# Two layer normalisations of the first layer moved from VectorE to ScalarE, with a shift made on GpSimd

### What does this kernel compute?

```
def _layernorm(x, axis=-1, eps=1e-05):
    m = jnp.mean(x, axis=axis, keepdims=True)
    v = jnp.var(x, axis=axis, keepdims=True)
    return (x - m) / jnp.sqrt(v + eps)

x = x + tanh(g_xattn[0]) * L0_xattn(_layernorm(x), ctx)   # windowed attention, 8 heads, window 16
x = x + tanh(g_ffn[0])   * L0_ffn(_layernorm(x))          # 16 experts, top 2, and a shared expert
x = x + tanh(g_xattn[1]) * L1_xattn(_layernorm(x), ctx, ctx)
x = x + tanh(g_ffn[1])   * L1_ffn(_layernorm(x))          # linear, weights from a lookup table
```

### Which lines change?

The normalise (x - mean) * rstd becomes x * rstd + shift with shift = -mean * rstd. GpSimd makes the shift as a third small operation behind the power, and ScalarE does the two normalises of the first layer; in its order the second normalise of tile i - 1 comes ahead of the copy of the transposes, and the first normalise of tile i + 1 ahead of the exponential. VectorE loses both normalises and gains waits for ScalarE to be done with X and the statistics before it overwrites them. The second layer keeps its normalises on VectorE.

```diff
         # GpSimd, in place of root() in the first layer
+            def root_shift():
+                pool.wait_ge(s.stats_ready, 1)
+                pool.sem_clear(s.stats_ready)
+                pool.tensor_scalar(veps[:, :], mv[:, 1:2], EPS, None, ALU.add).then_inc(s.veps_ready, 1)
+                pool.wait_ge(s.veps_ready, 1)
+                pool.sem_clear(s.veps_ready)
+                pool.tensor_tensor(rstd[:, :], veps[:, :], consts[:, 0:1], ALU.pow).then_inc(s.scale_ready, 1)
+                pool.wait_ge(s.scale_ready, 1)
+                pool.sem_clear(s.scale_ready)
+                pool.tensor_scalar(shift[:, :], mv[:, 0:1], rstd[:, 0:1], -1.0, ALU.mult, ALU.mult).then_inc(s.shift_ready, 1)
...
         # ScalarE
+            def normalise(src, out, done):
+                sc.activation(out, src, ACT.Identity, bias=shift[:, 0:1], scale=rstd[:, 0:1]).then_inc(done, 1)
+            def normalise_b(i):
+                shifted()                                  # waits for shift_ready
+                if later(i):
+                    sc.wait_ge(s.x2_stored, 16 * i)
+                    sc.wait_ge(s.x2_turned, i)
+                normalise(X[:, bass.ds(i, 1), :].squeeze(1), x2, s.b_normed)
+            def normalise_a(i):
+                shifted()
+                if later(i):
+                    sc.wait_ge(s.q_projected, i)
+                normalise(X[:, bass.ds(i, 1), :].squeeze(1), xn[:, :], s.a_normed)
...
             def turn(i, before2=True, before=True, after=True):
...
                 if before2:
                     gate_ffn(i - 2)
                 if before:
+                    normalise_b(i - 1)
                     turned(i - 1)
+                if after:
+                    normalise_a(i + 1)
                 exps(i)
...
         # VectorE
                 dve.wait_ge(s.xo2_ready, 2 * (i + 1))
+                dve.wait_ge(s.a_normed, TILES if not follows(i, 1) else i + 2)
                 dve.tensor_tensor(X[:, bass.ds(i, 1), :], X[:, bass.ds(i, 1), :], xo2.unsqueeze(1),
                                   ALU.add).then_inc(s.x1_ready, 1)
...
+                dve.sem_inc(s.x1_done, 1)
                 statistics(row_tile(i))
...
             def start(i):
                 dve.wait_ge(s.x_loaded, 16 * (i + 1))
+                if later(i, 2):
+                    dve.wait_ge(s.b_normed, i - 1)
...
                 qk(i, 2)
                 qk(i, 3)
-                if before:
-                    finish_residual(i - 1)
                 for n in range(4, len(QK_STEPS)):
                     qk(i, n)
                 if after:
                     start(i + 1)
                     aggregate()
                 scores_max(i)
-                if after:
-                    finish_start(i + 1)
```

More of the change, by code:

```diff
@@ L92, in build @@
         rstd = sb("rstd", [P, 1])
+        shift = sb("shift", [P, 1])
         ctx_t = sb("ctx_t", [P, T])
@@ L226, in build @@
         for name in """zeroed small_loaded layer1_loaded shared_loaded iota_done ident_done gates_done gbias_done x_loaded ctx_loaded
-                experts_loaded stats_ready veps_ready rstd_ready a_normed b_normed normed
+                experts_loaded stats_ready veps_ready rstd_ready scale_ready shift_ready a_normed b_normed normed
                 late_loaded
@@ L407, in turn @@
                 if before:
-                    root()
+                    root_shift()
                 if after:
-                    root()
+                    root_shift()
                 if before2:
@@ L569, in gate_ffn, with shifted @@
                 sc.activation(xffn, ps[:, 0, :], ACT.Copy, scale=gates[:, 2:3]).then_inc(s.xffn_ready, 1)
+            def normalise(src, out, done):
+                sc.activation(out, src, ACT.Identity, bias=shift[:, 0:1], scale=rstd[:, 0:1]).then_inc(done, 1)
+            def shifted():
+                sc.wait_ge(s.shift_ready, 1)
+                sc.sem_clear(s.shift_ready)
+            def normalise_b(i):
[9 more added lines that the diff above has]
+                normalise(X[:, bass.ds(i, 1), :].squeeze(1), xn[:, :], s.a_normed)
             def turn(i, before2=True, before=True, after=True):
@@ L584, in turn @@
                     copy_q(i + 1)
+            normalise_a(0)
             sc.wait_ge(s.iota_done, 4)
@@ L599, in _ @@
             gate_ffn(TILES - 2)
+            normalise_b(TILES - 1)
             turned(TILES - 1)
@@ L863, in _ @@
             aggregate()
-            finish_start(0)
             dve.wait_ge(s.gates_done, 1)
@@ L873, in _ @@
             residual(TILES - 1)
-            finish_residual(TILES - 1)
             for step in (copy_logits, top_logits, top_experts, expert_numbers, mark_experts):
```

### What does the profiler show before the change?

The page is one execution under the profiler, slowest core; times in us unless marked ns, Lnnn a source line. Parts: engine busy times, 40 slices in busy tenths (PEclk is TensorE's granted clock), DMA queues, the critical chain, the costliest instruction groups (busy, mean ns, idle before and its releaser), DMA issues.

```text
span 1013.9 us, 21232 instructions
## 1 busy us (share of the span) xinstructions
PE 889.5 (88%) x7910; PEld 575.3 (57%) x7911; DVE 762.2 (75%) x1135; ACT 263.9 (26%) x473; POOL 267.2 (26%) x363
## 2 busy tenths in 40 slices
PE   4789999999999999999998649999999389999997
PEld 1466566656665665556555526666656356665553
DVE  5688888888889888988887665565564467777773
ACT  1112111211121112111211003444444144444442
POOL 2011101110111111110101174465560344444431
PEclk9799999999999999999999859999999599999999
DMA  6011101110111100000000514445433222222210
GB/s 219 18 47 63 63 12 50 62 62 25 37 62 62 35 27 31 31 21 10 21 11 2 183 53 118 141 128 171 136 131 120 76 84 83 83 83 83 83 62 32
DMA packets 32296, 71.46 MB, mean 70 GB/s; under 512 B 6160, under 2 KB 6288, under 8 KB 32016
## 3 DMA queue, kind: packets, MB, share of 16 engines
q1 hardware_dynamic: 25568, 50.15, 13.9%
q0 software_dynamic: 6400, 20.98, 7.3%
q10 hardware_dynamic: 304, 0.01, 0.0%
HBM read 50.14 MB, written 20.97 MB: 70 GB/s over the span
## 4 chain that ended last, share of the span: by engine, by line
PE 46%; DVE 22%; POOL 13%; issue 10%; DMA 5%; DVEq 1%; ACT 1%; POOLq 1%; SPq 0%; ACTq 0%
PE ps L1094 44%; POOL rstd L399 4%; DVE w_exp L758 4%; DVE w_exp L728 3%; DMA work<-x_rows,cols 3%; DVE stats L689 3%; DVE X L1008 2%; PE ps L1098 2%; POOL veps L396 2%; POOL work L460 2%; POOL w_exp L482 2%; DVE w_exp L1019 2%; POOL cols L457 1%; DMA w_exp<-y_slots,cols 1%; DVE X L768 1%
## 5 line engine op out<-in xcount | busy, mean ns | idle before, releaser
L1094 PE MATMUL ps<-w_exp,work 128*32 128x256 f32 (+1 forms) x1504 | 208.1, 411 | 15.0 <-DVE w_exp L728 8.2
L758 DVE TENSOR_TENSOR w_exp<-ps,work 128x1024 f32<-128x1024 f32 x128 | 152.8, 1218 | 31.7 <-PE ps L1094 31.6
L1094 PEld LDWEIGHTS ps<-w_exp,work 128*32 128x32 f32 (+1 forms) x1504 | 115.8, 138 | 101.9 <-issue 44.8
L728 DVE TENSOR_TENSOR w_exp<-work 128x1024 f32<-128x1024 f32 (+1 forms) x96 | 146.5, 1569 | 5.2 <-ACT work L530 5.2
L1094 PE MATMUL ps<-w_exp,w_att 64*64 64x256 f32 (+1 forms) x2080 | 142.8, 391 | 2.1 <-ACT w_exp L663 0.7
L396 POOL TENSOR_SCALAR veps<-mv 128x1 f32<-128x1 f32 x64 | 26.9, 420 | 424.3 <-DVE mv L694 423.9
L1094 PEld LDWEIGHTS ps<-work,w_shared 128*128 128x128 f32 x1024 | 119.3, 195 | 12.8 <-issue 12.7
L1094 PE MATMUL ps<-work,w_shared 128*128 128x128 f32 x1024 | 125.2, 282 | 0.0
L1094 PE MATMUL ps<-work 32*128 32x256 f32 (+1 forms) x1156 | 92.8, 392 | 28.2 <-DVE w_exp L758 24.0
L1094 PE MATMUL ps<-w_exp 64*64 64x64 f32 (+1 forms) x1152 | 111.2, 271 | 3.8 <-DVE w_exp L1019 1.6
L1094 PEld LDWEIGHTS ps<-w_exp,w_att 64*64 64x64 f32 (+1 forms) x2080 | 77.9, 135 | 51.0 <-issue 21.9
(11 more groups left out here) (145 smaller groups left out, 1035.7 us busy)
## 6 DMA issues: line engine op xcount, KB each, us to landing
y_slots<-work SPq DMA_DIRECT2D x48, 256.0 KB, 2.9
ctx_t<-in_ctx SPq DMA_DIRECT2D x32, 256.0 KB, 3.0
w_exp<-in_w_gu SPq DMA_DIRECT2D x16, 512.0 KB, 3.7
X<-in_x SPq DMA_DIRECT2D x16, 256.0 KB, 3.9
w_exp<-in_w_dn SPq DMA_DIRECT2D x16, 256.0 KB, 4.2
x_rows<-work SPq DMA_DIRECT2D x16, 256.0 KB, 2.0
out<-w_exp SPq DMA_DIRECT2D x16, 256.0 KB, 2.0
w_shared<-in_w_sgu SPq DMA_DIRECT2D x1, 2048.0 KB, 9.4
```

What stands on the lines that cost most here:

```text
L728: dve.tensor_tensor(zr[slot][:, at * T:(at + nw) * T].rearrange("p (w t) -> p w t", w=nw), q.unsqueeze(1).broadcast_to([P, nw, T]), window ...
L758: dve.tensor_tensor(half_slot(n).rearrange("p (w c t) -> p c w t", w=GW, c=4), ps[:, bank:bank + 2, :].rearrange("p b (h w t) -> p (b h) w ...
L1094: return pe.matmul(out, lhsT, rhs, start=start, stop=stop, **kw)
```

### What were the times without the change?

| what | value |
|---|---|
| median of 3 runs (lowest to highest) | 1017.73 us (1017.5 to 1017.84) |
| the profiled execution, its own time | 1015.65 us |
| span of its records | 1013.9 us |
| granted TensorE clock, mean over the span | 0.956 of full speed |
| busy over the span: TensorE, VectorE, ScalarE, GpSimd | 889.5, 762.2, 263.9, 267.2 us |
| one turn of the first layer's loop, 300.0 to 333.5 us: TensorE, VectorE, ScalarE, GpSimd busy | 31.57, 29.62, 6.26, 4.18 us of 33.5 |
| granted TensorE clock in that turn | 1.00 |

### Faster or slower?

Slower: a run takes 10.7% more time than it did.

| what | before | after |
|---|---|---|
| median of 4 runs each (lowest to highest) | 1017.62 us (1015.43 to 1017.84) | 1126.45 us (1122.92 to 1129.02) |
| ratio to before, 95% interval | | 1.1072 (1.1032 to 1.1113) |
| the profiled execution, its own time | | 1129.02 us |
| span of its records | | 1127.3 us |
| mean granted TensorE clock | | 0.91 |

The account below looks back on a forecast made before the run. TensorE, delayed by the chain from statistics to transposes, was taken to bound the first layer's loop: 1.9 us a tile, 28.5 us over 15 tiles, about 1 us more at start and end, giving 1048 us, range 1026 to 1080 us.

Parts of the forecast that it names:

- TensorE's chain sets the pace, and VectorE's saved time counts for nothing: First layer's loop, 33.5 us a tile: TensorE sets the pace; 0.55 us and a 0.75 us wait off VectorE count as nothing.
- Tiny GpSimd operations get through only between products: GpSimd beside VectorE's products: add took 1.00 us, power 1.30 us, but 0.57 later, so they seem to pass only between products.
- The shift falls inside the fifth product, is held to its end, and delays the transposes by 1.9 us a turn: Second normalise: shift starts near 322.85 inside a 2.24 us product, ends near 324.6; transposes start near 325.5 instead of 323.60.
- The rival in which the power is held by one more product, 4.2 us a turn, 1080 us: Second normalise's chain on GpSimd: if a product holds the power too, near 4.2 us a tile, 1080 us; no separate chance given.
- The sum counts the delay alone: First layer's loop: 1.9 us a tile of later transposes, 28.5 us over 15 tiles, about 1 us more at start and end.
- The first normalise costs nothing in the loop: First normalise, moved to ScalarE: it has slack before the exponential and costs nothing in the loop.
- A ScalarE pass of 0.69 us: Second normalise, chain from statistics to transposes: a ScalarE pass of 0.69 us in place of 0.55 us.

### Why was the prediction wrong?

**Main cause.** The change put a GpSimd operation with a per-partition scalar (one value for each partition, read from a tile) beside VectorE's products of q and the shifted k, and took away the pause of VectorE in which it could have run. In nearly every turn the shift took 3.82 us instead of 0.26, TensorE's transposes waited 4.53 us instead of 0.22, and TensorE then worked at a lower granted clock (0.91 over the loop instead of 1.00), for about 3 us more. With VectorE made to pause behind the fourth product until the normalise was done, and all else of the change in place, the shift took 0.27 us, the clock stayed at 1.00, and the kernel took 1029.87 us instead of 1126.45.

- *TensorE's chain sets the pace, and VectorE's saved time counts for nothing.* Right. VectorE lost both normalises and the kernel lost 109 us. In the pausing kernel VectorE waits longer than before the change (2.08 us a turn), and the turn is only 1 us longer.
- *Tiny GpSimd operations get through only between products.* Right in that they are held up to the end of a product, but not that they must end there. Beside the products the add and the power took 0.99 and 1.30 us, as before, although VectorE no longer paused behind the fourth. The add ended just behind the third product; the power ended at 137.21 us, 0.51 us into the fifth, which had started at 136.70. The Trainium skill, page "SBUF — State Buffer", section "Who interferes with whom", says that a VectorE instruction with two inputs in SBUF contends with a GpSimd instruction that reads SBUF. Its section "Summary: rules for kernel authors" says that the second of the two to issue is blocked until the first is done. The trace agrees for the add: before the change it ended at 321.21 us, and the third product started at 319.93 and took 1.21 us (the mean of such products), so the add ended 0.07 us behind it. For the shift it does not: that was held for two products, 3.82 us.
- *The shift falls inside the fifth product, is held to its end, and delays the transposes by 1.9 us a turn.* This step failed. The shift did start inside the fifth product, but was held to the end of the sixth, 3.82 us in all, because of the form of its operands. Made from two tensors, with the factor -1 left out, it took 1.65 us beside the same products and the transposes waited 2.33 us, 2.11 more than before: that is nearly the step as it was forecast, and the kernel took 1074.42 us. And epsilon taken from a tile instead of an immediate, in the kernel before, stretched the add from 1.00 to 2.13 us, again one product more. That such an operation fetches the scalar in one gap between products and the tensor in the next fits all of this, but the runs show only the number of gaps, not what passes in each.
- *The rival in which the power is held by one more product, 4.2 us a turn, 1080 us.* The length of the delay was nearly met (4.31 us), but by luck: the power took 1.30 us as before, and the shift was held instead. And 1080 us left out the slower matmuls behind the wait.
- *The sum counts the delay alone.* This failed as well. The longer wait of TensorE was followed by slower matmuls: a projection of 1.02 us took 1.92, and the stretch from the transposes to the fourth group of scores 8.56 us instead of 5.51. The granted clock of that stretch was 0.60 instead of 1.00. Over 15 turns the waits sum to 66.8 us instead of 3.1, which is 63.7 more. Of the 110.5 us that the first layer lost, about 45 are then left for the clock, once 1.5 for longer waits of the second group of scores (7.6 us in all instead of 6.1) and 0.7 for the start (the first projection at 8.30 us instead of 7.63) are taken off. TensorE's busy time, for the same 7910 matmuls, grew by as much, from 889.5 to 934.9 us. The Trainium skill, page "TensorE: Matmul & The Clock Gate", Part 1, tells of two levels, 1.2 and 2.4 GHz, of which an idle array gets the lower. The trace agrees: the durations nearly double for some groups behind the wait, and come back to the old ones within the turn (1.07 us for the fourth group of scores).
- *The first normalise costs nothing in the loop.* Nearly right. With that half of the change alone a turn took 33.60 us instead of 33.53; the kernel was slower by 0.38% (0.22 to 0.55), most of which was not located.
- *A ScalarE pass of 0.69 us.* Slightly too small: from SBUF with scale and bias per partition it took 0.81 us.

With the shift held for one product and the clock kept, the forecast would have been near: the turn with the two-tensor shift took 35.72 us at full clock, 2.2 more than before. An estimate from that is 33 us over 15 turns and about 1050 us in all. The range left no room for the second product and the clock together.

### What carries over to other kernels?

When work is taken off a busy engine, look at what ran in the pauses that go with it: here VectorE's stop behind the fourth product was where the shift could have run in 0.27 us, as it did with the pause put back. A small operation that is put beside long two-input VectorE instructions is costed by the products that it must wait for, not by its own duration; with an immediate, or with two tensors, it was held for one product, with a per-partition scalar for two. And a new wait of a few microseconds on TensorE is priced with the slower matmuls that follow it, which here cost about 70% as much again as the waits themselves (45 us beside 63.7).

### What did the runs show of the hardware?

- A GpSimd operation on 128x1 elements with a per-partition scalar, issued beside a run of two-input VectorE products, ended 0.05 to 0.08 us behind the second product's end (3.82 us with products of 2048 elements, 2.13 us with 1024), while those with an immediate or with two tensors were held only for the first (add with an immediate 1.00 us, power 1.30, shift from two tensors 1.65). With no such product beside them they took 0.30, 0.26, 0.22, 0.57 and 0.19 us (add with a tile, shift with a scalar, add with an immediate, power, shift from two tensors).
- With the shift from two tensors, and a wait of 2.33 us a turn, the granted clock over a turn was 1.00, 0.95 or 0.91 (turns of 35.72, 37.04 and 38.75 us are examples). With a wait of 0.97 us it stayed at 1.00 over 420 us of the loop, and with waits of 4.53 us it was 0.91 over 510 us.
